# Tile 1's z turned by DMA, tile 3's statistics on VectorE, and another order of the first three steps

### What is the reference?

```python
xn = layernorm(x)                       # no gain, no bias
h  = layernorm(xn) * gamma + beta
keys, values = h @ Wk.T + bk, h @ Wv.T + bv
kw = exp((keys @ Wka.T + bka) / 16)
kw = kw / cumsum(kw, axis=1)            # along the 512 tokens
attn = cumsum(kw * keys, axis=1) * values
xq, xs = mx_quantize(xn)                # blocks of 32, fp6 e2m3 grid
wq, ws = mx_quantize(weight)
ffn = (xq * xs) @ (wq * ws).T + bias
out = x + attn + ffn
```

### What was edited?

Tile 1's z is no longer turned by TensorE (turn_z(0), turn_z(1) in step 0, with the two copies and two subtractions that split it). Instead ScalarE makes its high part in its own layout (z_high_first), GpSimd its low part (z_low(1) in step 0), and the DMA transpose turns it; the counts of the semaphores move by one with it. Tile 3's statistics move from ScalarE to VectorE. The block maxima and scales of tiles 2 and 3 are taken one step earlier. GpSimd does attend before quantise in step 2. ScalarE does both exponentials (weight) ahead of d_high in step 2, take_keys(0) ahead of weight(1) in step 1, and normalise of tile 2 earlier in step 0. The load of tile 0 goes ahead of that of Wk. Cut to its core:

```diff
         def z_landed(m, k):
-            return z_in[k % Z_RING], 16 * (m // Z_RING) + (16 if k % Z_RING >= 2 else 0)
+            return z_in[k % Z_RING], 16 * (m // Z_RING) + (16 if k % Z_RING >= 1 else 0)
...
             rows_in(wka_nat, wka, s_wka)
+            load(0, 0, 0)
             rows_in(w_nat[KEY], wk, s_w[KEY])
-            load(0, 0, 0)
...
                 def score(h):
-                            if k < 2:
-                                wait(pe, zlo_first, 2 * k + 2)
+                            if k < 1:
+                                wait(pe, zlo_first, 2)
                             else:
                                 wait(pe, *z_landed(n, k))
...
 (TensorE, step 0)
                     spread_top()
-                    turn_z(0)
-                    turn_z(1)
                     turn_weights(KEY, F[1])
...
 (ScalarE)
+                def z_high_first():
+                    wait(act, z_done, 2)
+                    copy(z_parts[:, 1, 0], z[:, 1], zhi_done)
...
 (ScalarE, step 0)
                     d_high()
-                    early_sums(3)
-                    z_high_turned(0)
-                    z_high_turned(1)
+                    z_high_first()
                     high(KEY, F[1])
                     log_sum(0)
                     high(VAL, G[3])
                     log_sum(1)
                     sum_beta(VAL, 4)
+                    normalise(0)
+                    normalise(1)
                     share(0)
+                    normalise(2)
+                    normalise(3)
                     take_keys(0)
-                    early_means(3, 5)
                     high(FFN, F[1])
                     share(1)
-                    normalise(0)
-                    normalise(1)
-                    normalise(2)
-                    normalise(3)
+                    z_high()
                     take_keys(1)
-                    z_high()
-                    early_squares(3, 6)
-                    early_variances(3, 7)
-                    bias_high()
+                    guess()
 (ScalarE, step 1)
                     weight(0)
+                    take_keys(0)
                     weight(1)
-                    take_keys(0)
-                    guess(1)
+                    bias_high()
                     log_sum(0)
                     take_keys(1)
+                    share(0)
                     d_high()
-                    share(0)
                     log_sum(1)
                     take_value()
...
 (ScalarE, step 2)
-                    d_high()
                     weight(0)
                     weight(1)
+                    d_high()
                     log_sum(0)
                     take_keys(0)
+                    share(0)
                     guess(1)
-                    share(0)
                     take_keys(1)
                     log_sum(1)
                     share(1)
+                    take_value()
                     normalise(0)
...
 (GpSimd)
 (step 0)
                     scale_key_value()
+                    z_low(1)
                     d_low(0)
 (step 2)
+                    weigh_keys()
+                    z_low(1)
+                    d_low(0)
+                    attend()
+                    quantise()
+                    dequantise()
...
 (VectorE, step 0)
                     sum_weights(0)
                     sum_weights(1)
-                    z_low(0)
-                    z_low(1)
                     low(KEY, F[1])
                     subtract_log(0)
                     low(VAL, G[3])
+                    block_max(1)
                     subtract_log(1)
-                    block_max(1)
                     block_scale(0, 1)
+                    tile_stats(3)
+                    block_scale(1, 1)
                     low(FFN, F[1])
-                    block_scale(1, 1)
+                    block_scale(2, 1)
+                    tile_mean_var(3)
                     value_coefs()
-                    block_scale(2, 1)
-                    take_early(3)
-                    tile_stats(4)
                     radicand(0)
                     radicand(1)
                     halve()
-                    tile_mean_var(4)
+                    block_max()
+                    block_scale(0)
+                    for s in range(5):
+                        refine(s)
+                    block_scale(1)
+                    tile_stats(4)
+                    block_scale(2)
 (VectorE, step 1)
                     sum_weights(0)
+                    pool_keys(0)
                     sum_weights(1)
-                    pool_keys(0)
                     subtract_log(0)
-                    for s in range(5):
-                        refine(s, 1)
                     pool_keys(1)
                     subtract_log(1)
                     attend()
-                    block_max(1)
-                    block_scale(0, 1)
+                    tile_mean_var(4)
                     tile_stats(5)
-                    block_scale(1, 1)
+                    tile_stats(6)
                     tile_mean_var(5)
-                    block_scale(2, 1)
-                    tile_stats(6)
+                    block_max()
+                    block_scale(0)
+                    block_scale(1)
+                    block_scale(2)
                     tile_stats(7)
...
 (VectorE, step 2)
                         refine(s, 1)
-                    block_max(1)
-                    block_scale(0, 1)
-                    block_scale(1, 1)
-                    block_scale(2, 1)
                     tile_stats()
```

More of the change, by code:

```diff
@@ L329, in turn_z @@
             def turn_z(n, k):
-                if runs(n, 1) and k + 1 >= 2:
-                    ready, read = n, 2 * (n - 3) + 2
+                if runs(n, 1) and k + 1 >= 1:
+                    ready, read = n + 1, 2 * (n - 3) + 2
                     if not isinstance(n, int):
@@ L482, in turn_z @@
                         wait(pe, zlo_first, 2 * (k + 1))
-                    elif k == 0:
-                        pe.wait_ge(s_up, 1)
-                    turn_tiles((T, G[2] if k < 0 else F[0])[f], [z[:, (k + 1) % 2, j, f * P:(f + 1) * P] for j in range(J)], zt_done)
+                    turn_tiles((T, G[2])[f], [z[:, (k + 1) % 2, j, f * P:(f + 1) * P] for j in range(J)], zt_done)
                 def turn_back(pair):
@@ L528, in value @@
                             wait(pe, attn0_done, n - 1)
-                            if k == 1:
-                                pe.wait_ge(zlo_first, 4)
                         elif runs(n, 0):
@@ L619, in z_high_turned @@
                     wait(act, zt_done, 2 * (k + 1) + 1 + f)
-                    copy(z_turned[:, k + 1, 0, :, f], (T, G[2] if k < 0 else F[0])[f][:].rearrange("p (j t) -> p j t", j=J), zhi_first)
+                    copy(z_turned[:, k + 1, 0, :, f], (T, G[2])[f][:].rearrange("p (j t) -> p j t", j=J), zhi_first)
                 def z_high():
@@ L624, in z_high @@
                         wait(act, z_done, n + 3)
-                        if k + 2 >= 4:
+                        if k + 2 >= 3:
                             wait(act, *z_landed(n, k))
                         copy(z_parts[:, k % 2, 0], z[:, k % 2], zhi_done)
+                def z_high_first():
+                    wait(act, z_done, 2)
+                    copy(z_parts[:, 1, 0], z[:, 1], zhi_done)
                 def d_high():
@@ L700, in normalise @@
                             wait(act, q_done, n + 1)
-                            wait(act, zlo_done, n - 1)
+                            wait(act, zlo_done, n)
                         ins = act.activation(z[:, i, j], xs[:, (n + 2) % X_RING, j], ACT.Identity,
@@ L803, in step @@
                     normalise(3)
-                    take_value()
                     z_high()
@@ L905, in z_low @@
                         m, q = n + off, (k + off) % 2
-                        wait(pool, zhi_done, m - 1)
+                        wait(pool, zhi_done, m)
                         pool.tensor_tensor(z_parts[:, q, 1], z[:, q], z_parts[:, q, 0], ALU.subtract).then_inc(zlo_done, 1)
@@ L947, in step @@
                     dequantise()
-                if k > 1:
+                if k == 2:
+                    weigh_keys()
[4 more added lines that the diff above has]
+                    dequantise()
+                if k > 2:
                     weigh_keys()
@@ L1064, in z_low @@
                     dve.wait_ge(zhi_first, 2 * (k + 1) + 1 + f)
-                    dve.tensor_tensor(z_turned[:, k + 1, 1, :, f], (T, G[2] if k < 0 else F[0])[f][:].rearrange("p (j t) -> p j t", j=J),
+                    dve.tensor_tensor(z_turned[:, k + 1, 1, :, f], (T, G[2])[f][:].rearrange("p (j t) -> p j t", j=J),
                                       z_turned[:, k + 1, 0, :, f], ALU.subtract).then_inc(zlo_first, 1)
@@ L1081, in tile_mean_var @@
                     if t is not None or k == 2:
-                        wait(dve, bn_done, J * (q + 1 if q < 2 else q - 1))
```

(9 more changed lines are left out.)

### Where does the old version spend its time?

One profiled execution on the slowest core, in us unless ns is written; L12 is line 12 of the kernel. 1 busy time (PEld: TensorE's weight loads), 2 busy tenths in 40 slices (PEclk: granted clock), 3 DMA queues, 4 the chain that ended last, 5 costly groups with the idle time before them and its releaser, 6 DMA issues.

```text
span 430.2 us, 7815 instructions
## 1 busy us (share of the span) xinstructions
PE 395.9 (92%) x2293; PEld 234.5 (54%) x2293; DVE 382.9 (89%) x785; ACT 334.8 (78%) x551; POOL 380.1 (88%) x215
## 2 busy tenths in 40 slices
PE   4449866799999999999999999999999999999996
PEld 3324433466656555555656665565555666666564
DVE  2995989699999999999999999999999998888675
ACT  1877946588888888889788888888889888888650
POOL 1696584999999999999999999999999999999952
PEclk9977898699999999999999999999999999999999
DMA  7904248367897787777778887777765566867642
GB/s 215 282 28 100 49 98 193 99 161 187 196 171 182 155 180 185 171 177 178 177 182 195 193 195 157 163 174 181 177 170 131 129 137 146 148 146 149 146 100 98
DMA packets 165396, 67.76 MB, mean 157 GB/s; under 512 B 131200, under 2 KB 165376, under 8 KB 165376
## 3 DMA queue, kind: packets, MB, share of 16 engines
q1 hardware_dynamic: 165376, 67.52, 67.8%
HBM read 18.22 MB, written 16.78 MB: 81 GB/s over the span
## 4 chain that ended last, share of the span: by engine, by line
PE 81%; issue 0%; POOL 0%; DVE 0%; DVEq 0%; POOLq 0%
PE product L455 15%; PE product L454 15%; PE product L456 15%; PE result_bank L495 7%; PE result_bank L472 6%; PE result_bank L474 6%; PE result_bank L473 6%; PE turned L455 3%; PE turned L456 3%; PE result_bank L466 3%; PE turned L454 3%; POOL attn L922 0%; DVE xs L1173 0%; DVEq L76 0%; POOL xd L895 0%
## 5 line engine op out<-in xcount | busy, mean ns | idle before, releaser
L454 PE MATMUL product<-z_turned,w_hi 128*128 128x512 f16 x320 | 123.1, 385 | 11.7 <-ACT keys L651 6.4
L455 PE MATMUL product<-z_turned,w_hi 128*128 128x512 f16 x320 | 123.3, 385 | 0.0
L456 PE MATMUL product<-z_turned,w_lo 128*128 128x512 f16 x320 | 123.0, 384 | 0.0
L1144 DVE TENSOR_TENSOR_SCAN sums<-w,zero_bank 128x512 f32<-128x512 f32 x64 | 77.2, 1208 | 1.6 <-ACT w L642 1.6
L1158 DVE TENSOR_TENSOR_SCAN pooled<-keys,zero_bank 128x512 f32<-128x512 f32 x64 | 76.8, 1201 | 0.1
L914 POOL TENSOR_TENSOR keys<-keys,w 128x1024 f32<-128x1024 f32 x32 | 75.8, 2370 | 0.0
L882 POOL TENSOR_TENSOR q<-z,q_mul 128x1024 fp8e4<-128x1024 f32 x32 | 61.5, 1922 | 14.3 <-DVE q_back L1197 14.3
L642 ACT ACTIVATE w<-product,att_bias,att_scale 128x512 f32<-128x512 f32 x64 | 49.4, 777 | 28.8 <-PE product L456 27.3
L702 ACT ACTIVATE z<-xs,z_bias,rs 128x256 f32 (+1 forms) x124 | 69.3, 588 | 2.5 <-DVE z_bias L1131 2.5
L472 PE MATMUL result_bank<-w_hi,d_turned 128*128 128x256 f16 x256 | 70.4, 275 | 0.0
L473 PE MATMUL result_bank<-w_hi,d_turned 128*128 128x256 f16 x256 | 70.3, 275 | 0.0
(11 more groups left out here) (119 smaller groups left out, 663.5 us busy)
## 6 DMA issues: line engine op xcount, KB each, us to landing
xs<-in_L_attn_hidden_states SPq DMA_DIRECT2D x32, 512.0 KB, 4.6
result<-xs SPq DMA_DIRECT2D x31, 512.0 KB, 4.8
d_turned<-d_parts SPq DMA_TRANSPOSE x32, 4.7
result<-xs SPq DMA_DIRECT2D x2, 256.0 KB, 2.2
z_turned<-z_parts SPq DMA_TRANSPOSE x30, 4.4
wka_nat<-in_L_attn_Wka SPq DMA_DIRECT2D x1, 256.0 KB, 2.9
w_nat<-in_L_attn_Wk SPq DMA_DIRECT2D x1, 256.0 KB, 3.1
w_nat<-in_L_ffn_weight SPq DMA_DIRECT2D x1, 256.0 KB, 7.5
```

Of the source, the lines that this page charges most:

```text
L454: pe.matmul(bank[:], w_hi[m][:, f, rows], turned[:, 0, :, f], start=(f == 0), stop=False)
L455: pe.matmul(bank[:], w_hi[m][:, f, rows], turned[:, 1, :, f], start=False, stop=False)
L456: last = pe.matmul(bank[:], w_lo[m][:, f, rows], turned[:, 0, :, f], start=False, stop=(f == H - 1))
L1144: dve.tensor_tensor_scan(sums[:, k % 2, h], w[:, k % 2, h], zeros, 0.0, ALU.add, ALU.add).then_inc(sum_done, 1)
```

### How fast was the old version?

| | us |
|---|---|
| median of 3 runs | 432.75 (431.64 to 433.83) |
| the profiled execution, its own time | 431.99 |
| its span | 430.2 |
| TensorE busy | 395.9 (92%) |
| VectorE busy | 382.9 (89%) |
| GpSimd busy | 380.1 (88%) |
| ScalarE busy | 334.8 (78%) |

### What was expected?

TensorE, gapless between 100 and 200 us, was the bound, so only an earlier start counts. Its path's 7.8 us, partly lost to later gaps because of GpSimd, was taken as 5: 432.75 - 5.0 = 427.8 us, range 423.5 to 432.0.

### What happened to the run time?

Change in run time: -1.6%.

| | before | after |
|---|---|---|
| median, us | 433.19 (431.64 to 433.83, 4 runs) | 426.18 (425.70 to 426.67, 4 runs) |
| ratio to before | | 0.9843 (95% interval 0.9813 to 0.9873) |
| the profiled execution | 431.99 | 426.67 |
| its span | 430.2 | 424.8 |

A forecast was written before the change was run, and what follows sets the result against it.

The forecast's parts named there:

- The turn back of step 3: TensorE's first MATMUL reading attn: chain of 5.67 us idle, q, xd, attn cut, start from 78.17 to about 70.3 us.
- Value's second product in step 2: TensorE, behind VectorE's scan, which statistics of tiles 5 to 7 precede: from 65.09 to about 62.7 us.
- The exponentials first in the third step: ScalarE, step 2: no longer idles 5.21 us for xd before its exponentials.
- The first key product: TensorE's start: eight transposes (1.6 us) and two VectorE subtractions (0.66, 0.67) removed ahead of w_lo, about 1.2 us earlier.
- Its landing: Tile 1's DMA turn, an added cost, lands near 37 us, when the score of tile 1 is due.
- The wait of 2.08 us for keys in step 1: TensorE's wait at 47.23: keys eviction moves ahead of the second exponential, which takes most of it.
- the forecast's way to a slower kernel: Late DMA turn or VectorE's longer first step delays scans; gaps leave the clock low: 436 us; slower 0.09.
- The sum: TensorE's path alone gains 7.8 us, but GpSimd's third step starts only about 4.3 us earlier; 5 us taken.

### Why was the prediction right?

The prediction was 427.8 us (423.5 to 432.0), faster with a chance of 0.74; the kernel took 426.18 us against 433.19 before, ratio 0.9843 (0.9813 to 0.9873).

**The main cause.** In the kernel before, the scales of tile 3 were written at the end of VectorE's third step. GpSimd stood idle 5.67 us for them, and only then did quantise, dequantise and the product attn, in this order; TensorE waited 5.60 us for attn, and ran at 1.2 GHz for 4.1 us behind that wait, from 78.17 to 82.24 us. The change cures this twice: it takes the scales a step earlier, and it lets GpSimd do attn ahead of quantise. With both cures taken out of the changed kernel and all else left in, it took 431.23 us, ratio 0.9977 (0.9956 to 0.9998) to before: 5.8 of the 6.8 us that the ratio of after tells were gone. With the early scales alone put into the kernel before, it took 428.12 us, ratio 0.9904, a gain of 4.1 us. So the chain of tile 3 is shown to carry most of the gain. All other parts together bring 2.6 us once the scales are early (from 0.9904 to 0.9843), and next to nothing while the chain stands. Among them, tile 3's statistics on VectorE, the new order of the loads and ScalarE's earlier take_value were not run by themselves; the last has ScalarE take val at 67.25 us, where with the early scales alone attn waited 2.48 us for it.

**The turn back of step 3, forecast to go from 78.17 to about 70.3 us.** It went to 69.98. Right, and the reason too, but the prediction put it down to two edits without weighing them. They do not add up: with the old order of GpSimd alone restored, the time was 425.38 us (ratio 0.9842, as after); with the late scales alone restored, 427.67 us (0.9893). Early scales suffice; attn first is only a half substitute, since quantise and dequantise, 3.8 us of work, then come behind an idle wait of 2.87 us instead of filling it.

**Value's second product in step 2, forecast to go from 65.09 to about 62.7 us.** It went to 63.12. The reason was VectorE's statistics of tiles 5 to 7 ahead of the scan, and putting d_high back ahead of the exponentials in the changed kernel (426.55 us) confirms it: ScalarE's exponentials come 3 us or more later there and the scan waits only 0.36 us for them. The exponentials first in the third step, which the prediction listed among the removals, bring about 1 us (ratio 0.9865 without them, 0.9843 with them), and the intervals do not tell it from nothing.

**The first key product, forecast about 1.2 us earlier.** Between the two traced executions this step missed: it came 0.20 us earlier (33.27 to 33.07). The transposes and subtractions were gone, but the two executions ran at different clocks. TensorE's first score product and first key product (start, duration, instruction, [idle before, releaser]), in the kernel before:

```profile
19.17 0.38 PE L454 MATMUL product<-z_turned,w_hi 128*128 128x512 f16 x1 [2.36 <-DVE w_lo L1031]
...
33.27 0.61 PE L454 MATMUL product<-z_turned,w_hi 128*128 128x512 f16 x1 [2.93 <-DVE w_lo L1031]
```

in the kernel before with tile 3's scales moved a step earlier, an edit that touches nothing ahead of these two products:

```profile
18.56 0.59 PE L454 MATMUL product<-z_turned,w_hi 128*128 128x512 f16 x1 [2.51 <-DVE w_lo L1031]
...
34.09 0.61 PE L454 MATMUL product<-z_turned,w_hi 128*128 128x512 f16 x1 [2.93 <-DVE w_lo L1031]
```

and in the kernel after:

```profile
18.73 0.59 PE L454 MATMUL product<-z_turned,w_hi 128*128 128x512 f16 x1 [2.96 <-DVE w_lo L1033]
...
33.07 0.61 PE L454 MATMUL product<-z_turned,w_hi 128*128 128x512 f16 x1 [1.73 <-DVE w_lo L1033]
```

The same two products in all traced kernels, with the clock granted between them:

| kernel | first score product | clock granted, 20 to 27 us | first key product | between |
|---|---|---|---|---|
| before | 19.17 | 1.00 | 33.27 | 14.10 |
| before, tile 3's scales a step earlier | 18.56 | 0.59 | 34.09 | 15.53 |
| after | 18.73 | 0.50 | 33.07 | 14.34 |
| after, tile 3's scales late | 18.92 | 0.88 | 32.12 | 13.20 |
| after, GpSimd's attend behind quantise | 18.29 | 0.50 | 32.62 | 14.33 |
| after, with both of these | 18.09 | 0.50 | 32.43 | 14.34 |
| after, d_high ahead of the exponentials | 19.28 | 0.50 | 33.62 | 14.34 |
| after, tile 1 turned by TensorE | 19.42 | 0.50 | 34.96 | 15.54 |

The low clock is thus not bound to the change: it stands in one of the two traces with the old start. Compared at the low clock, the stretch takes 15.53 and 15.54 us with tile 1 turned by TensorE and 14.33 or 14.34 us with it turned by DMA, which is the forecast 1.2 us. So the term was sized rightly, and what the prediction lacked is that the same instructions ran at either clock in different executions. What decides the clock there was not tested. With tile 0 loaded ahead of Wk, TensorE waits 2.53 us for Wk (its first product began at 7.51 instead of 5.59 us); what that order costs or gives by itself was not run.

That the DMA turn has its worth was shown by turning tile 1 on TensorE again in the changed kernel: 427.89 us, ratio 0.9895, about 2.2 us more than after by the ratios, with intervals that overlap a little. Its landing, forecast near 37 us, came 4.6 us behind the issue at 33.28; the product that reads it started at 37.93, right behind the one before it. Where the chain of tile 3 is not cured, little of that is seen: with the DMA turn in and both cures out, the whole rest of the change, the turn included, was worth 0.23%.

**The wait of 2.08 us for keys in step 1, forecast to go for the most part.** It went whole: tile 2's score started at 49.34 instead of 53.27, 3.9 us earlier. Of these, 2.5 us went at once to a wait for attn (TensorE's turn back at 53.32), behind ScalarE's val, which comes after d_high and a logarithm. The prediction did not name this wait. It is the forecast's way to a slower kernel in small, a new gap with a low clock behind it: the matmuls of 512 columns were 0.43 us apart until 57.15 us. It did not outweigh the rest, as the step from that turn back to the next took 16.66 us instead of 23.61.

**The sum.** It took the 7.8 us of the turn back in step 3, minus 2.8 us, since GpSimd's next step would start only 4.3 us earlier. That step started 4.27 us earlier (77.98 to 73.71), and 1.9 us were given back in step 3 (waits of 2.17 us for keys and 1.23 us for attn) and 0.8 us behind it, 2.7 in all. So the sum holds in the two profiled executions, whose times differ by 5.3 us where 5.0 were forecast. Between the medians the gain is 7.0 us, and the forecast is 1.6 us above the measured time. Which term is off by that is open: single executions spread by 2.2 us in the kernel before (431.64 to 433.83 us). The traced one of before had the full clock in its start, where the other trace of that start had the low one; at the same clock the start alone gains 1.2 us instead of the 0.20 of the traced pair. How the executions without a trace started is not known.

### What carries over to other kernels?

At the start of a software pipeline, look for the last wait of the bottleneck engine and follow it back through the engines' written orders: here a few small VectorE instructions for the next tile, written last in a step, held two large GpSimd instructions and the one that TensorE needed behind them. Move the small producers up before anything is reordered on their consumer; two cures of one chain do not add, and gains made ahead of a wait stay invisible until it is gone. Reckon with a restart at the low clock behind each long wait of TensorE, and compare the steps by one mark in each to see what is given back. Before two traces are compared in a stretch, look whether the same clock was granted in both.

### What did the runs show of the hardware?

A wait of TensorE costs more than its length: behind the 5.60 us before the turn back at 78.17 the step took 1.97 us longer than a steady one, without a wait in it. The clock can fall after TensorE has resumed. In the changed kernel with tile 3's scales late, the products behind a wait of 3.64 us were 0.22 us apart from 78.83 us and 0.43 us from 80.09 to 83.1 us (granted clock 0.51 from 79.7 to 83.1). In the kernel before with these scales early, a wait of 1.95 us was followed by a full-speed turn back and then by 0.51 from 76.9 to 80.3 us. Behind the wait of 2.17 us before 78.39 in the kernel after the clock stayed at 1.00 until 100 us. So the length of one gap alone does not tell which clock follows, and the duration of the first instruction behind a gap does not either. The clock also differs between executions of the same instructions: granted 1.00 and 0.59 from 20 to 27 us in two traces with the start of the kernel before, and from the first score product to the first key product 14.10 and 15.53 us. At either clock the spacing of 512-column matmuls (0.43 and 0.22 us) is what the Trainium skill, "TensorE: Matmul & The Clock Gate", section "Wait — 56ns, not 53.3ns?", gives as 426.7 and 215.7 ns; the traces agree.
